# Last stage on VectorE: gated product that keeps its maximum, one accumulated minimum, merged scalar chains

### What is the reference?

```python
def _L3_cond_ref(h_t, z, W, b, alpha):
    Wh, Wz, leak = W[:, :D], W[:, D:], 1.0 - alpha
    def step(h, z_t):
        gate = jax.nn.sigmoid(h @ Wh.T + z_t @ Wz.T + b)
        h_new = jnp.tanh(h * leak + gate * z_t)
        return (h_new, h_new)
    ...

def _act_quant(x):
    scale = 127.0 / jnp.clip(jnp.max(jnp.abs(x), axis=-1, keepdims=True), 1e-05)
    xq = jnp.clip(jnp.round(x * scale), -128.0, 127.0) / scale
    ...
def _bitlinear(x, w):
    return jnp.einsum('bsi,oi->bso', _act_quant(x), _weight_quant(w))
gate = jax.nn.silu(_bitlinear(x, w_gate))      # INNER = 1024
up = _bitlinear(x, w_up)
return _bitlinear(gate * up, w_down)
```

### What does the change do?

Six edits, all in the last stage:

- the gated product is a custom instruction, tensor_tensor_reduce, that also writes the largest element of the product; the second half starts from the first half's maximum
- the two reductions over 512 columns (largest absolute value) become one tensor_scalar over 1024 columns that accumulates the minimum, and one scalar step that negates it and takes the larger of it and the maximum
- the scalar chain of Q has one step less, and some of its products are written as tensor_scalar with a pointer operand
- the waits of the gated product stand apart from it, and in the first half a scalar step of Q lies between wait and product
- mixz of the second step stands ahead of the rounding of xq, not behind it
- the leak product on GpSimd waits for the second split of the state (s3_lo) and not for the state (h3)

```diff
@@ -1780,20 +1780,26 @@
 
             col = lambda x, i: x[:, bass.ds(i, 1)]
             kmax, ks, kr = (kx_[:, j:j + 1] for j in range(3))
-            qmax = [qa[:, j:j + 1] for j in range(2)]
-            qs, qv, qr = (qa[:, j:j + 1] for j in range(2, 5))
-
-            def largest(u, par, half):
-                dve.wait_ge(sg("u2"), 2 * u + half + 1)
-                dve.tensor_reduce(qmax[half], u2[par][:, half * 512:half * 512 + 512], AX, ALU.max,
-                                  apply_absolute_value=True).then_inc(sg("q_own"), 1)
-
-            def gated(c, par, half):
+            qmax, qv, qr, *qtop = (qa[:, j:j + 1] for j in range(5))
+            ujunk = view(area_x, 7168, INNER)
+
+            def smallest(u, par):
+                dve.wait_ge(sg("u2"), 2 * u + 2)
+                dve.tensor_scalar(ujunk, u2[par], 1.0, 0.0, ALU.mult, ALU.min, accum_out=qmax).then_inc(sg("q_own"), 1)
+                dve.wait_ge(sg("q_own"), 4 * u + 1)
+                dve.tensor_scalar(qmax, qmax, -1.0, qtop[1], ALU.mult, ALU.max).then_inc(sg("q_own"), 1)
+
+            def activated(c, half):
                 dve.wait_ge(sg("silu"), 2 * c + half + 1)
                 if half == 0 and from_third(c):
                     dve.wait_ge(sg("aq"), 2 * c - 2)
-                dve.tensor_tensor(u2[par][:, half * 512:half * 512 + 512], sg_[half], bank[5 + 2 * half][:],
-                                  ALU.mult).then_inc(sg("u2"), 1)
+                if half == 1:
+                    dve.wait_ge(sg("u2"), 2 * c + 1)
+
+            def gated(par, half):
+                dve.tensor_tensor_reduce(u2[par][:, half * 512:half * 512 + 512], sg_[half], bank[5 + 2 * half][:],
+                                         1.0, qtop[0] if half else 0.0, ALU.mult, ALU.max, qtop[half])\
+                   .then_inc(sg("u2"), 1)
 
             def slot(i, par=None):
                 par = i % 2 if par is None else par
@@ -1805,23 +1811,21 @@
                     r_ = res[:, :, bass.ds(c * P, P)]
                     dve.tensor_tensor(r_, bank[3][:, 0:D].rearrange("p (k x) -> p k x", k=KB), r_, ALU.add)\
                        .then_inc(sg("x4"), 1)
+                if u is not None:
+                    activated(u, 0)
                 if q is not None:
-                    dve.wait_ge(sg("q_own"), 5 * q + 2)
-                    dve.scalar_tensor_tensor(qs, qmax[0], qmax[1], col(kap, q), ALU.max, ALU.mult)\
-                       .then_inc(sg("q_own"), 1)
+                    dve.wait_ge(sg("q_own"), 4 * q + 2)
+                    dve.tensor_scalar(qv, qmax, col(kap, q), EPS_Q, ALU.mult, ALU.max).then_inc(sg("q_own"), 1)
                 if u is not None:
-                    gated(u, 1 - par, 0)
-                if q is not None:
-                    dve.wait_ge(sg("q_own"), 5 * q + 3)
-                    dve.tensor_scalar(qv, qs, EPS_Q, None, ALU.max).then_inc(sg("q_own"), 1)
+                    gated(1 - par, 0)
                 if live:
                     mixz(2 * i)
                 if q is not None:
-                    dve.wait_ge(sg("q_own"), 5 * q + 4)
+                    dve.wait_ge(sg("q_own"), 4 * q + 3)
                     dve.reciprocal(qr, qv).then_inc(sg("q_own"), 1)
-                    dve.tensor_tensor(col(ko, q), qv, winvo, ALU.mult).then_inc(sg("ko"), 1)
-                    dve.wait_ge(sg("q_own"), 5 * q + 5)
-                    dve.scalar_tensor_tensor(usc[:, par:par + 1], col(kap, q), qr, c127, ALU.mult, ALU.mult)\
+                    dve.tensor_scalar(col(ko, q), qv, winvo, None, ALU.mult).then_inc(sg("ko"), 1)
+                    dve.wait_ge(sg("q_own"), 4 * q + 4)
+                    dve.tensor_scalar(usc[:, par:par + 1], qr, col(kap, q), 127.0, ALU.mult, ALU.mult)\
                        .then_inc(sg("qs"), 1)
                 if live:
                     split(2 * i, par, 0)
@@ -1834,28 +1838,30 @@
                     dve.tensor_reduce(kmax, bank[2][:, 0:D], AX, ALU.max, apply_absolute_value=True)\
                        .then_inc(sg("f1_own"), 1)
                 if u is not None:
-                    gated(u, 1 - par, 1)
+                    activated(u, 1)
                 if f is not None:
                     dve.wait_ge(sg("f1_own"), 3 * f + 1)
                     dve.tensor_scalar(ks, kmax, EPS_Q, 1.0 / 127.0, ALU.max, ALU.mult).then_inc(sg("f1_own"), 1)
                 if u is not None:
-                    largest(u, 1 - par, 0)
+                    gated(1 - par, 1)
                 if f is not None:
                     dve.wait_ge(sg("f1_own"), 3 * f + 2)
                     dve.reciprocal(kr, ks).then_inc(sg("f1_own"), 1)
-                    dve.tensor_tensor(gsc[:, 1 - par:2 - par], ks, winv[:, 0:1], ALU.mult)
-                    dve.tensor_tensor(col(kap, f), ks, winv[:, 1:2], ALU.mult)
+                    dve.tensor_scalar(gsc[:, 1 - par:2 - par], winv[:, 0:1], ks, None, ALU.mult)
+                    dve.tensor_scalar(col(kap, f), winv[:, 1:2], ks, None, ALU.mult)
+                if live:
+                    mixz(2 * i + 1)
+                if f is not None:
                     dve.wait_ge(sg("f1_own"), 3 * f + 3)
                     dve.tensor_scalar(xq[1 - par], bank[2][:, 0:D], kr, ROUND, ALU.mult, ALU.add).then_inc(sg("xq"), 1)
                 if live:
-                    mixz(2 * i + 1)
                     split(2 * i + 1, par, 1)
                 for g in listed(TURN, i, 1):
                     back(dve, g)
                 for g in listed(SPLIT, i, 1):
                     z_low(dve, g)
                 if u is not None:
-                    largest(u, 1 - par, 1)
+                    smallest(u, 1 - par)
 
             l3_slots(dve, slot)
 
@@ -1870,7 +1876,7 @@
             pool.tensor_tensor(hl, cond[:], leakt[:], ALU.mult).then_inc(sg("hl"), 1)
 
             def keep(t, par, s):
-                pool.wait_ge(sg("h3"), t + 1)
+                pool.wait_ge(sg("s3_lo"), 2 * t + 2)
                 pool.tensor_tensor(hl, h3[par][:, :, s, :], leakt[:], ALU.mult).then_inc(sg("hl"), 1)
 
             def slot(i, par=None):
```

### What did one profiled run look like?

One profiled execution on the slowest core, in us unless ns is written; L12 is line 12 of the kernel. 1 busy time (PEld: TensorE's weight loads), 2 busy tenths in 40 slices (PEclk: granted clock), 3 DMA queues, 4 the chain that ended last, 5 costly groups with the idle time before them and its releaser, 6 DMA issues.

```text
span 1002.4 us, 40186 instructions
## 1 busy us (share of the span) xinstructions
PE 856.5 (85%) x16627; PEld 704.0 (70%) x16658; DVE 714.6 (71%) x2217; ACT 624.0 (62%) x1283; POOL 74.3 (7%) x87
## 2 busy tenths in 40 slices
PE   6998679999999999999997976948666788888885
PEld 3443669999999999999997756924554555555553
DVE  2345657777777777777776457765979999999994
ACT  2554546666666666666664561028876777777786
POOL 0000000000000000000000000672000111111110
PEclk9999979999999999999999997968978999999998
DMA  9400000000000000000000050003000000000001
GB/s 336 186 1 1 2 2 4 4 1 0 0 0 0 0 0 0 0 0 0 0 3 3 3 199 2 2 1 127 0 2 1 2 23 21 21 11 21 21 18 36
DMA packets 10499, 26.32 MB, mean 26 GB/s; under 512 B 1089, under 2 KB 7489, under 8 KB 9281
## 3 DMA queue, kind: packets, MB, share of 16 engines
q1 hardware_dynamic: 10432, 25.38, 6.9%
HBM read 21.18 MB, written 4.19 MB: 25 GB/s over the span
## 4 chain that ended last, share of the span: by engine, by line
PE 34%; DVE 30%; issue 11%; ACT 11%; POOL 2%; DVEq 2%; DMA 1%; ACTq 0%; SPq 0%
PE bank L618 17%; PE bank L662 7%; PE bank L1096 2%; DVE area_x L1772 2%; DVE h L809 2%; DVE shi L812 2%; POOL h L1362 2%; ACT area_x L1682 2%; ACT area_s L700 2%; PE bank L1155 2%; DVE area_x L1768 2%; ACT tc L707 2%; DVE small L1788 2%; PE bank L1017 1%; DVE area_x L1776 1%
## 5 line engine op out<-in xcount | busy, mean ns | idle before, releaser
L618 PE MATMUL bank<-shi,area_h 128*128 128x64 f16 x4096 | 198.4, 194 | 8.0 <-DVE shi L812 7.9
L618 PE MATMUL bank<-area_x,area_w 128*128 (+1 forms) x6144 | 201.3, 193 | 4.1 <-issue 3.1
L618 PEld LDWEIGHTS bank<-shi,area_h 128*128 128x128 f16 x4096 | 188.2, 98 | 10.0 <-DVE shi L812 8.7
L618 PEld LDWEIGHTS bank<-area_x,area_w 128*128 128x128 f16 x6144 | 190.5, 98 | 6.3 <-issue 5.8
L700 ACT ACTIVATE area_s<-bank,tiny 128x256 f32<-128x256 f32 x256 | 107.0, 468 | 116.8 <-PE bank L618 115.5
L618 PE MATMUL bank<-slo,area_h 128*128 128x64 f16 x2048 | 137.8, 194 | 0.0
L618 PEld LDWEIGHTS bank<-slo,area_h 128*128 128x128 f16 x2048 | 125.7, 98 | 0.0
L662 PE MATMUL bank<-area_x,area_w 128*128 128x256 f16 x576 | 73.7, 279 | 20.7 <-DVE area_x L837 18.4
L794 DVE SCALAR_TENSOR_TENSOR area_s<-area_s 128x128 f32<-128x128 f32 x128 | 36.9, 288 | 63.6 <-ACT area_s L700 63.6
L809 DVE SCALAR_TENSOR_TENSOR h<-area_s,tc 128x128 f32 (+1 forms) x128 | 37.3, 291 | 59.2 <-ACT tc L707 59.2
L662 PEld LDWEIGHTS bank<-area_x,area_w 128*128 128x128 f16 x576 | 53.6, 100 | 30.6 <-DVE area_x L837 20.4
(11 more groups left out here) (263 smaller groups left out, 1737.4 us busy)
## 6 DMA issues: line engine op xcount, KB each, us to landing
h<-in_xt SPq DMA_DIRECT2D x8, 512.0 KB, 12.4
out_xt<-res SPq DMA_DIRECT2D x16, 256.0 KB, 2.5
area_w<-in_wqkv SPq DMA_DIRECT2D x1, 3072.0 KB, 10.2
area_x<-in_low SPq DMA_DIRECT2D x8, 256.0 KB, 12.1
h<-in_wh SPq DMA_DIRECT2D x2, 1024.0 KB, 14.8
h<-in_wx SPq DMA_DIRECT2D x2, 1024.0 KB, 15.7
area_s<-in_wsm SPq DMA_DIRECT2D x2, 768.0 KB, 8.3
area_h<-in_wo SPq DMA_DIRECT2D x1, 1024.0 KB, 11.3
```

What stands on the lines that cost most here:

```text
L618: mm = pe.matmul(gbank(l, s)[:, b * N:(b + 1) * N], w[:, k, b * P:(b + 1) * P], src(k), start=False, skip_group_check=True, stop=(last and ...
```

### How fast was the old version?

| what | value |
|---|---|
| median of 3 runs | 1005.31 us |
| the profiled execution, time / span | 1004.2 us / 1002.4 us |
| busy: TensorE / VectorE / ScalarE / GpSimd | 856.5 / 714.6 / 624.0 / 74.3 us |
| last stage, 748 to 1002 us, busy: TensorE / VectorE / ScalarE / GpSimd | 197.06 / 221.36 / 192.84 / 30.08 us |
| one full slot of the last stage (852.90 to 860.09 us) | 7.19 us |
| chain that ended last, by engine | TensorE 34%, VectorE 30%, issue 11%, ScalarE 11% |

### What was predicted before the run?

The prediction took VectorE to set the last stage's 7.19 us slot. Savings of -0.59 and additions of +0.48 us gave -0.11 us a slot, over 29 full slots -3 us: 1002 us, range 987 to 1009.

### Did it help?

Change in run time: +0.44%.

The changed kernel took 1009.23 us (median of 9 runs, 1007.16 to 1010.65) against 1004.98 us for the kernel before beside it (9 runs). The ratio is 1.0044, with a 95% interval of 1.0031 to 1.0058: slower by 0.44%. The profiled execution took 1010.44 us with a span of 1008.6 us.

The account below looks back on a forecast made before the run.

Parts of the forecast that it names:

- the price of the rewrite: VectorE, per slot: one pass -0.07, scalar step gone -0.15, negation +0.15, keeping the maximum +0.10, kmax step +0.08 us.
- The terms of the two moves: Last stage, per slot: second mix ahead of the rounding -0.37 us, ScalarE's gate +0.15, later leak product nothing.
- VectorE sets the slot: Last stage: VectorE sets the 7.19 us period, busy 66.04 of 72 us, against TensorE 59.67 and ScalarE 57.33.
- The pass and its negation against the two maxima: VectorE, per slot: one 1024-column pass of 1.12 us for two maxima of 1.19, -0.07; negation waiting for its result, +0.15.
- the chance that it runs at the 0.59 ns a column of a plain tensor_scalar: The accumulating pass at the plain rate would save a further 0.5 us a slot, giving about 989 us.
- Keeping the maximum: VectorE's two gated products of 512 columns: +0.10 us a slot, stated as a guess.
- The scalar steps: VectorE's scalar chain, per slot: first step goes, about -0.15 us; step on kmax directly behind its reduction, +0.08.
- The second mix was to run ahead of the rounding: VectorE before the second split: the rounding of xq falls into the 0.37 us wait for the state's tanh, -0.37 us.
- The wait for ScalarE's gate: At VectorE's second mix: reached earlier, it finds ScalarE's gate not quite ready, +0.15 us a slot.
- GpSimd's later leak product costs nothing: Leak product in the last stage: over 1 us to spare before its reader, so moving it later costs nothing.
- The way to slower: Custom product and each accumulated result cost 0.15 us more, three times a slot; slot grows 0.2 to 0.3, near 1011 us.
- The way to faster: The accumulating pass running at 0.59 ns a column saves a further 0.5 us a slot, about 989 us.

### Why was the prediction wrong?

The main cause of the outcome: the rewrite of the quantization on VectorE (the product that keeps its maximum, the accumulated minimum with its negation, the small products with a pointer operand) is a loss of its own. Alone it made the kernel 2.06% slower (1023.74 us against 1004.54), a slot growing from 7.19 us to 7.70 and 8.12 us in turn. The two moves that came with it (the second mix ahead of the rounding, the leak product on GpSimd later) alone made it 1.03% faster (993.86 us). The whole change is what is left over: 0.44% slower, 1009.23 us against 1004.98. The forecast was 1002 us, by a sum of -0.11 us a slot. The step of the prediction that failed is the price of the rewrite: its terms came to +0.11 us a slot, and it cost +0.50 us, and 0.42 us more at each turn of the loop, for which there was no term. The terms of the two moves came to -0.22 us and they gave -0.40 us, which hid part of the miss.

- That VectorE sets the slot, and that TensorE and ScalarE have room, was right as long as the slot is near 7.2 us. With both moves and no rewrite the slot stopped at 6.96 us on average, with waits of 0.20 us for TensorE in every second slot and for ScalarE in every slot.
- The end of the loop was in no term. The changed list ends with a 0.2 us step that waits for the accumulated result, and the loop of two slots turns right behind it; VectorE then stands idle for 0.41 us, at each of the ten turns that the trace shows. With only the place of the loop's end moved, the instructions and their order unchanged, the idle time went away and the kernel took 1005.29 us, 0.9995 of before (0.9978 to 1.0012) and not 1.0044. That is the whole difference between slower and no difference; against the forecast of 1002 us it is about 4 of the 7 us. With a short waiting step put at the end of the slot in the kernel before, the same 0.40 us came up there.
- The pass and its negation against the two maxima were forecast as -0.07 +0.15 = +0.08 us. Measured start to start, 1.46 us against 1.19: +0.27. The pass itself was sized right, 1.14 us against a forecast of 1.12, so the chance that it runs at the 0.59 ns a column of a plain tensor_scalar did not come in. What was mis-sized is the step behind it, put at 0.15 us: 0.12 us until it can start on the accumulated result, and 0.21 us for the negation itself.
- Keeping the maximum was forecast at +0.10 us for two products and cost 0.07: none with a constant start value (677 ns busy against 680), 0.07 us with a pointer (0.67 us in the queue against 0.60).
- The scalar steps: one step less was forecast at -0.15 us and the kmax step right behind its reduction at +0.08. The stretches that hold them changed by -0.08, and by +0.12 beside the second product's 0.07. The step that went was no gain in number: the negation takes its place, and a slot has nine one-column steps before and after. That small products rewritten with a pointer operand would be slower was in no term: the group behind the reciprocal takes 0.30 us against 0.19.
- The second mix was to run ahead of the rounding, which then fills VectorE's wait for the tanh of the state: -0.37 us was forecast and -0.38 measured. The wait for ScalarE's gate that this brings was forecast at 0.15 us; it shows as 0.18 us of idle time, and the mix starts 0.26 us later than it does behind the same products without the wait. This part of the reasoning held.
- That GpSimd's later leak product costs nothing was true and missed the point: it gains. Taken alone it made the kernel 0.59% faster (1000.7 us), since the second half of the split fell from 425 to 293 ns; in the changed kernel the two splits of a slot hold the queue 0.28 us less. Without this unforeseen gain the changed kernel should have been slower still; no run took this move alone out of it.
- The way to slower that was named was the custom product and each accumulated result 0.15 us dearer than allowed, three times a slot, a slot 0.2 to 0.3 us longer and a kernel near 1011 us. By the prediction's own numbers it would be -0.11 + 0.45 = +0.34 us a slot, near 1015 us. Measured, 0.19 us too little was allowed for pass and negation, nothing too little for the products, and the loop's end was not seen. That the time came out near 1011 us is luck: the unforeseen gain of the leak product and the unforeseen turns of the loop offset each other in part. (The way to faster has a small slip too: 0.5 us over 29 slots off 1002 us is 987 us, not 989.)

The terms add up: +0.50 us for the rewrite, -0.28 for the splits, -0.38 for the wait, +0.26 for the gate, together +0.11 with rounding, against a forecast of -0.11, and 0.42 us for each turn of the loop on top. Over the 22 slots and ten turns of the loop that is 2.4 + 4.2 = 6.6 us, where the two traces differ by 6.7 us; outside the loop the changed kernel won back 1.1 us.

### What carries over to other kernels?

Folding a reduction into another instruction pays only if the pass that it replaces goes away altogether: here the maximum came at 0 to 0.07 us, but the minimum still needed a full pass, so nothing was saved and a waiting step was added. Look at what stands last in a loop's body: behind a long instruction no cost of the loop's turn showed, behind a short one that had to wait for a result 0.4 us did, and with that step put at the head of the next slot the 0.4 us was gone. When several edits go in together, try each alone: here two moves were worth 1.0%, and the rewrite beside them lost 2.1%.

### What did the runs show of the hardware?

The turn of a loop on VectorE cost 0.40 to 0.43 us when the last instruction was a one-column step that had waited for its predecessor, in three kernels (slots of 7.30 and 7.73 us, 7.42 and 7.82, 7.70 and 8.12), and nothing that shows behind an instruction of 0.67 or 1.21 us. Whether it is the shortness of the last step or its wait that brings the cost out was not tested. What VectorE does in this time is not seen in the trace; it is charged to "issue".

VectorE's second half of the split reads two tensors from on-chip memory. It took 425 ns when GpSimd's product ran beside it, 293 ns when it did not. GpSimd in the kernel before, where the split's second half ran from 859.15 to 859.57:

```profile
...
858.94 0.49 POOL L1874 TENSOR_TENSOR area_x<-area_x,cond 128x128 f32<-128x128 f32 x1 [3.27 <-ACT area_x L1682]
...
```

GpSimd in the changed kernel, where it ran from 859.40 to 859.69:

```profile
...
859.78 0.46 POOL L1880 TENSOR_TENSOR area_x<-area_x,cond 128x128 f32<-128x128 f32 x1 [2.75 <-DVE area_x L1778]
...
```

Before, GpSimd's product ended at 859.43, so that 0.28 of the split's 0.42 us lay beside it. After, it starts behind the split and runs beside the accumulating pass, which took 1213 ns there; in the rewrite alone, where GpSimd ran beside the split again, the pass took 1206 ns, so it is hardly slowed. The first half of the split, with one input, took 226 ns in the kernel before, beside GpSimd's product, and 227 ns in the changed kernel, without it. The Trainium skill, "SBUF — State Buffer", section "Who interferes with whom", says that only the port pair that VectorE and GpSimd share causes contention, and that it is an exclusive lock. The trace agrees in the direction, 425 ns against 293 for an instruction with two inputs, and in that instructions with one input took nearly the same beside GpSimd. It does not show a full exclusion: of 0.28 us beside GpSimd's product the split lost 0.13.

The accumulating tensor_scalar took 1213 ns for 1024 columns of 32 bits where the plain one took 1207 ns for 2048. The Trainium skill, "VectorE: DVE Perf Modes", section "The perf-mode tier table (the rule you actually need)", gives tensor_scalar on such data twice the rate of tensor_reduce. The trace agrees for the plain form, 0.59 ns a column; the accumulating form, which the table does not list apart, ran at 1.18.
